# Gate logits in four column strips, gates in whole rows, and two operations moved, in a one-layer vision tower

**Profiler page.** The page is one execution under the profiler, slowest core; times in us unless marked ns, Lnnn a source line. Parts: engine busy times, 40 slices in busy tenths (PEclk is TensorE's granted clock), DMA queues, the critical chain, the costliest instruction groups (busy, mean ns, idle before and its releaser), DMA issues.

```text
span 582.3 us, 10934 instructions
## 1 busy us (share of the span) xinstructions
PE 553.1 (95%) x3020; PEld 271.9 (47%) x3020; DVE 474.9 (82%) x1427; ACT 289.3 (50%) x856; POOL 390.8 (67%) x393
## 2 busy tenths in 40 slices
PE   6889999999999999999999999999999999999995
PEld 5765254444535444453544445354454534444353
DVE  4988989797988979798897979879797996858463
ACT  2575343636555363654536365463536545364461
POOL 1449567693948759394875939588493957859571
PEclk9999999999999999999999999999999998999999
DMA  6100240614326061432605144250524316050301
GB/s 203 38 2 0 52 118 10 127 52 99 87 50 137 8 133 47 95 92 45 143 6 123 58 85 104 38 148 4 113 71 89 81 29 140 2 97 34 64 34 37
DMA packets 113326, 42.15 MB, mean 72 GB/s; under 512 B 100977, under 2 KB 101618, under 8 KB 113138
## 3 DMA queue, kind: packets, MB, share of 16 engines
q1 hardware_dynamic: 112802, 41.14, 30.9%
q10 hardware_dynamic: 432, 0.32, 0.2%
q0 software_dynamic: 32, 0.00, 0.0%
HBM read 25.24 MB, written 16.19 MB: 71 GB/s over the span
## 4 chain that ended last, share of the span: by engine, by line
PE 55%; DVE 21%; ACT 12%; issue 7%; POOL 4%; DMA 1%; POOLq 0%; DVEq 0%; ACTq 0%
PE ps L1266 37%; ACT xn L615 6%; PE py L1279 5%; ACT yn L654 4%; DVE topi L890 3%; PE ps L1224 3%; DVE halves L851 2%; DVE gap L884 2%; PE ps L1198 2%; PE ps L1147 2%; DVE hc L787 2%; DVE top L878 2%; DVE ss L799 2%; DVE ht L915 2%; DVE stats L859 1%
## 5 line engine op out<-in xcount | busy, mean ns | idle before, releaser
L508 POOL TENSOR_TENSOR hg<-rl,gt 128x512 f32<-128x512 f32 x192 | 237.4, 1276 | 14.2 <-ACT rl L664 14.1
L944 DVE SCALAR_TENSOR_TENSOR hg<-ps,nb,gt 128x512 f32<-128x512 f32 x320 | 220.8, 744 | 8.9 <-PE ps L1266 2.2
L1266 PE MATMUL ps<-xs,w1f 64*128 64x512 f32 x1024 | 227.0, 596 | 0.2 <-ACT rl L664 0.2
L1279 PE MATMUL py<-hg,w2s 128*64 128x512 f32 x960 | 211.9, 594 | 0.0
L664 ACT ACTIVATE rl<-ps,b1s 128x512 f32<-128x512 f32 x192 | 131.7, 687 | 106.1 <-PE ps L1266 105.4
L1266 PEld LDWEIGHTS ps<-xs,w1f 64*128 64x128 f32 x1024 | 106.5, 188 | 110.1 <-issue 103.2
L1279 PEld LDWEIGHTS py<-hg,w2s 128*64 128x64 f32 x960 | 67.6, 137 | 130.1 <-issue 128.5
L640 ACT ACTIVATE sq<-yc 128x64 f32<-128x64 f32 x120 | 28.9, 242 | 93.0 <-DVE yc L983 93.0
L491 POOL TENSOR_TENSOR yg<-yn,vectors_sb 128x512 f32<-128x512 f32 x15 | 19.0, 1267 | 68.5 <-ACT yn L654 68.5
L479 POOL TENSOR_TENSOR shift<-nmean,rstd 128x8 f32<-128x8 f32 x16 | 3.3, 204 | 63.4 <-DVE rstd L865 63.4
L615 ACT ACTIVATE xn<-h,shift,rstd 128x64 f32<-128x64 f32 x128 | 44.2, 427 | 1.5 <-POOL shift L479 1.5
(11 more groups left out here) (120 smaller groups left out, 591.1 us busy)
## 6 DMA issues: line engine op xcount, KB each, us to landing
gt<-gates_turned SPq DMA_DIRECT2D x120, 64.0 KB, 2.3
xin<-in_patches SPq DMA_DIRECT2D x16, 256.0 KB, 3.8
y_mem<-y SPq DMA_DIRECT2D x60, 64.0 KB, 2.2
f<-y_mem SPq DMA_DIRECT2D x15, 256.0 KB, 3.4
out<-res SPq DMA_DIRECT2D x15, 256.0 KB, 3.7
x_mem<-x SPq DMA_DIRECT2D x56, 64.0 KB, 2.5
xs<-x_mem SPq DMA_DIRECT2D x14, 256.0 KB, 2.9
tokens_mem<-ht SPq DMA_DIRECT2D x52, 64.0 KB, 2.2
```

The costliest lines, as they stand in the source:

```text
L508: nc.gpsimd.tensor_tensor(hg[g % GRING][:, :], rl[n % RRING][:, :], gt[par][:, tile_of(q)], ALU.mult).then_inc(gated_pool, 1)
L944: nc.vector.scalar_tensor_tensor(hg[g % GRING][:, :], ps[bank_of(g)][:, :], nb1[:, c:c + 1], gt[par][:, tile_of(q)], ALU.max, ALU.mult).th ...
L1266: nc.tensor.matmul(ps[bank_of(g)][:, :], w1f[rows, c * P:(c + 1) * P], xs[par][rows, :], start=True, stop=True).then_inc(s_done, 1)
L1279: last = nc.tensor.matmul(py[tile * C:(tile + 1) * C, :], w2s[:, c * C:(c + 1) * C], hg[(g + tile) % GRING][:, :], start=c == 0, stop=c == ...
```

**Timings so far.**

| what | value |
| --- | --- |
| median of 3 runs | 583.12 us (582.68 to 584.27) |
| the profiled execution | 584.13 us, its span 582.3 us |
| granted PE clock | 0.996 of full speed |
| PE busy | 553.1 us (95%) |
| DVE busy | 474.9 us (82%) |
| POOL busy | 390.8 us (67%) |
| ACT busy | 289.3 us (50%) |
| chain that ended last, by engine | PE 55%, DVE 21%, ACT 12%, issue 7%, POOL 4% |

**Reference program.**

```python
h = einsum('bnk,ek->bne', patches, W) + b + pos_embed            # tokens
h = h + attention(layernorm(h))                                   # linear attention, 8 heads, k and v normalised by head
x = layernorm(h)
gate_logits = x @ gate_w + gate_b                                 # E = 16 experts
topk_vals, topk_idx = top_k(gate_logits, 2)
topk_w = softmax(topk_vals)
hid = relu(einsum('bsh,ehf->bsef', x, w1) + b1)                   # F = 128, all experts are computed
expert_out = einsum('bsef,efh->bseh', hid, w2) + b2
y = x + sum_over_two(topk_w * chosen(expert_out))
out = h + layernorm(y) * gamma + beta
```

**Patch.** The logits of batches 1 to 15 are computed the other way round: the gate weights (32 columns, two token blocks' 16 experts) are the stationary side and the tokens move, so that the four products write four strips of 32 partitions. ACT adds the gate bias, a column now, from PSUM to PSUM, and DVE transposes the result in 32x32 blocks into `logit`. Thereby the order of the gates changes: POOL writes them in plain order, their transpose leaves in one transfer of whole rows instead of four, and they come back in pieces of 512 B instead of 4 KB; all readers of `gt` use the view `gates_of`. Apart from that, DVE's transpose of the tokens (`turn_tokens_32`) moves from before the statistics to after `normalise_heads`, POOL's `add_beta` from the end of its step to before `shift_again`, and SP's token transfers behind the gates' and the output's.

```diff
@@ -269,6 +271,12 @@
             if value > 0:
                 eng.wait_ge(s, value)
 
+        def pairs(buf):
+            return buf[:, :].rearrange("p (j q) -> p j q", q=P)
+
+        def gates_of(par, tile, first=0, last=TT):
+            return gt[par][:, :].rearrange("p (j n q) -> p n j q", n=TILES, q=P)[:, tile, first:last]
+
         def bank_of(g):
             return g % STEP % BANKS
...
@@ -317,18 +325,15 @@
 
                 sp.wait_ge(gates32_ready, k)
                 wait(sp, gates_in, UN * 16 * (k - 1))
-                for a in range(P // 32):
-                    sp.dma_start(gates_turned[:, 32 * a:32 * (a + 1)].rearrange("(b i) j -> i b j", i=32),
-                                 gates32[32 * a:32 * (a + 1), :].rearrange("i (b j) -> i b j", j=32)
-                                 ).then_inc(gates_out, 16)
+                sp.dma_start(gates_turned[:, :], gates32[:, :]).then_inc(gates_out, 16)
 
             def gates_from_memory(k, par):
 
-                sp.wait_ge(gates_out, P // 32 * 16 * k)
+                sp.wait_ge(gates_out, 16 * k)
                 wait(sp, y_pairs, CHUNKS * (k - 1))
                 for u in range(UN):
-                    sp.dma_start(gt[par][u * NE:(u + 1) * NE, :],
-                                 gates_turned.rearrange("(e t) j -> e (t j)", t=T)).then_inc(gates_in, 16)
+                    sp.dma_start(gt[par][u * NE:(u + 1) * NE, :].rearrange("e (t q) -> e t q", t=T),
+                                 gates_turned.rearrange("(t e) q -> e t q", t=T)).then_inc(gates_in, 16)
 
             def rows_to_memory(mem, pieces, out_sem):
...
@@ -391,16 +396,16 @@
                     load(s + 4, par)
                 if has(s + 1):
                     gates_to_memory(s + 1)
-                if has(s + 3):
-                    tokens_to_memory(s + 3)
                 if has(s + 1):
                     gates_from_memory(s + 1, 1 - par)
                 if has(s + 3):
-                    tokens_from_memory(s + 3)
+                    tokens_to_memory(s + 3)
                 if has(s + 2):
                     x_to_memory(s + 2)
                 if has(s + 1):
                     y_to_memory(s)
+                if has(s + 3):
+                    tokens_from_memory(s + 3)
                 if has(s + 2):
                     x_from_memory(s + 2, par)
                 if has(s + 1):
...
@@ -466,11 +471,14 @@
                 nc.gpsimd.tensor_tensor(experts(gat2), experts(hit2), per_block(wt2, NE),
                                         ALU.mult).then_inc(gats_ready, 1)
                 pool.wait_ge(gats_ready, 2 * k + 2)
-                def by_place(buf):
-                    return buf[:, :].rearrange("p (j n e) -> p j n e", n=TILES, e=NE)
-
-                nc.gpsimd.tensor_tensor(gates[:, :].rearrange("p (e n j) -> p j n e", n=TILES, j=TT),
-                                        by_place(gat1), by_place(gat2), ALU.add).then_inc(gates_ready, 1)
+                if k == 0:
+                    def by_place(buf):
+                        return buf[:, :].rearrange("p (j n e) -> p j n e", n=TILES, e=NE)
+
+                    nc.gpsimd.tensor_tensor(gates[:, :].rearrange("p (e n j) -> p j n e", n=TILES, j=TT),
+                                            by_place(gat1), by_place(gat2), ALU.add).then_inc(gates_ready, 1)
+                else:
+                    nc.gpsimd.tensor_tensor(gates[:, :], gat1[:, :], gat2[:, :], ALU.add).then_inc(gates_ready, 1)
 
             def shift_again(k):
                 pool.wait_ge(rstd2_ready, k + 1)
...
@@ -505,7 +513,7 @@
                     pool.wait_ge(g_copied, 2)
                 else:
                     pool.wait_ge(gates_in, UN * 16 * s)
-                nc.gpsimd.tensor_tensor(hg[g % GRING][:, :], rl[n % RRING][:, :], gt[par][:, tile_of(q)],
+                nc.gpsimd.tensor_tensor(pairs(hg[g % GRING]), pairs(rl[n % RRING]), gates_of(par, q % TILES),
                                         ALU.mult).then_inc(gated_pool, 1)
 
             def bias_products():
...
@@ -544,12 +552,11 @@
                 if has(s + 3):
                     center_tokens(s + 3)
                 if has(s + 2):
+                    add_beta(s + 2)
                     shift_again(s + 2)
                 if has(s - 1):
                     times_gamma(s - 1)
                     add_residual(s - 1)
-                if has(s + 2):
-                    add_beta(s + 2)
 
             pipeline(step)
...
@@ -631,8 +638,13 @@
             def copy_gates(k, par, half):
                 act.wait_ge(g_turned, 2 * k + half + 1)
                 wait(act, y_pairs, CHUNKS * (k - 1))
-                nc.scalar.activation(gt[par][:, half * W:(half + 1) * W], ps[2 + half][:, :],
-                                     ACT.Copy).then_inc(g_copied, 1)
+                nc.scalar.activation(gates_of(par, half), pairs(ps[2 + half]), ACT.Copy).then_inc(g_copied, 1)
+
+            def add_gate_bias_rows(k):
+
+                act.wait_ge(logits_done, k + 1)
+                nc.scalar.activation(ps[4][:, P:2 * P], ps[4][:, 0:P], ACT.Identity,
+                                     bias=gbias_rows).then_inc(biased_ready, 1)
 
             def square_last(k):
                 act.wait_ge(yc_ready, k + 1)
...
@@ -713,6 +725,8 @@
                             relu(s, q)
                 if s == 0:
                     copy_x(1, 1, bank=1)
+                if has(s + 1):
+                    add_gate_bias_rows(s + 1)
                 if has(s - 1):
                     square_last(s - 1)
                     root_last(s - 1)
...
@@ -872,6 +886,11 @@
                 nc.vector.tensor_tensor(experts(logit), ps[4][:, 0:T * NE].rearrange("p (t e) -> p t e", e=NE),
                                         over_blocks(gbias, NE), ALU.add).then_inc(logit_ready, 1)
 
+            def turn_logits_32(k):
+
+                dve.wait_ge(biased_ready, k)
+                nc.vector.transpose(logit[:, :], ps[4][:, P:2 * P]).then_inc(logit_ready, 1)
+
             def top_values(k):
                 dve.wait_ge(logit_ready, k + 1)
                 for t in range(T):
...
@@ -941,9 +960,8 @@
                     dve.wait_ge(gates_in, UN * 16 * s)
                 if s == 0 and q == 0:
                     dve.wait_ge(nb1_ready, 1)
-                nc.vector.scalar_tensor_tensor(hg[g % GRING][:, :], ps[bank_of(g)][:, :], nb1[:, c:c + 1],
-                                               gt[par][:, tile_of(q)], ALU.max,
-                                               ALU.mult).then_inc(gated_dve, 1)
+                nc.vector.scalar_tensor_tensor(pairs(hg[g % GRING]), pairs(ps[bank_of(g)]), nb1[:, c:c + 1],
+                                               gates_of(par, q % TILES), ALU.max, ALU.mult).then_inc(gated_dve, 1)
 
             def by_chunk(buf):
                 return buf[:, :].rearrange("p (n c) -> p n c", c=C)
...
@@ -1055,7 +1073,7 @@
                         if not on_pool(q):
                             gate_chunk(s, par, q)
                 if has(s + 1):
-                    add_gate_bias(s + 1)
+                    turn_logits_32(s + 1)
                 if has(s + 2):
                     scale_attention(s + 2, par)
                 if has(s + 1):
...
@@ -1076,7 +1094,6 @@
                     turn_gates_32(s + 1)
                 if has(s + 3):
                     center_heads(s + 3)
-                    turn_tokens_32(s + 3)
                 if has(s + 2):
                     statistics(s + 2, 0)
                     statistics(s + 2, 1)
...
@@ -1095,6 +1112,7 @@
                     head_denominators(s + 3)
                     invert_heads(s + 3)
                     normalise_heads(s + 3)
+                    turn_tokens_32(s + 3)
                 if has(s + 2):
                     turn_x_32(s + 2)
                 if has(s + 1):
...
@@ -1220,9 +1238,15 @@
                     pe.wait_ge(ffn_in, 3 * 16)
                 x_in_place(k)
                 bank_after_slot(k - 1, 25)
-                for j in range(TT):
-                    last = nc.tensor.matmul(ps[4][:, 2 * j * NE:2 * (j + 1) * NE], xs[par][:, j * P:(j + 1) * P],
-                                            gw2[:, :], start=True, stop=True)
+                if k == 0:
+                    for j in range(TT):
+                        last = nc.tensor.matmul(ps[4][:, 2 * j * NE:2 * (j + 1) * NE], xs[par][:, j * P:(j + 1) * P],
+                                                gw2[:, :], start=True, stop=True)
+                else:
+                    for j in range(TT):
+                        last = nc.tensor.matmul(ps[4][2 * j * NE:2 * (j + 1) * NE, 0:P], gw2[:, :],
+                                                xs[par][:, j * P:(j + 1) * P], start=True, stop=True,
+                                                skip_group_check=True)
                 last.then_inc(logits_done, 1)
 
             def turn_gates(k, half):
...
@@ -1284,7 +1308,7 @@
                         pe.wait_ge(out_weights, 2)
```

(15 more changed lines are left out.)

**After the run.** New time over old: 0.9752, so faster.

| what | before | after |
| --- | --- | --- |
| median | 583.69 us (582.68 to 584.31, 4 runs) | 568.83 us (568.72 to 570.13, 4 runs) |
| ratio | 1 | 0.9752, 95% interval 0.973 to 0.9774 |
| the profiled execution, its span | 584.13 us, 582.3 us | 568.82 us, 567.0 us |
| a middle step, hidden product to hidden product | 34.15 us | 33.15 us |

The account below looks back on a forecast made before the run. PE and a chain through DVE, POOL and ACT were taken to bind the middle steps together. The chain's 1.2 us over 13 steps gives 15.6 us, less some 0.6 us for collisions: 568 us, from 561 to 578.

Parts of the forecast that it names:

- PE and the chain bind together: Middle steps: nearly always busy PE and a DVE, POOL, ACT chain both bind; PE waits about 0.9 us a step.
- PE's own room: PE in middle steps: wait gone, 0.9 us, plus 0.5 us from the logits, could give 1.4 us a step.
- The logits' cost on PE: Logits on PE, 1.01 us a step before, estimated at 0.3 to 0.6 us with four strips.
- The token transpose: DVE, ahead of the statistics: moved behind normalise_heads into idle time, it takes 0.70 us a step off the chain.
- DVE's wait for the attention and add_beta's place: DVE's wait goes and POOL's gating is no longer delayed; these overlap, counted once as 0.4 us a step.
- Plain gates on POOL: POOL working on gates in plain order: 0.1 us a step off the chain.
- The strided views of the gates: Reading gates through strided views, priced at nothing because it lies off the binding path.
- The sum of 1.2 us a step: Chain's gain in middle steps: 0.70 + 0.4 + 0.1 us, less than PE can follow.
- the 0.6 us set aside for collisions: Over the whole run: some 0.6 us of the gain lost to new collisions.
- The way to a slower time: DVE's center_heads also waits for POOL's moved add_beta, 1.33 us a step, giving about 585 us; slower had chance 0.08.

**Why the prediction came out near the time, and where its steps were off.**

The time was forecast at 568 us and is 568.83 us. Main cause of the gain: a chain of DVE, POOL and ACT work set the length of each middle step, and the two moves shortened it; the turned logits gave PE the room to follow. Moves alone brought 583.78 us to 574.49 us, the logits and gates alone only to 581.59 us, both together to 568.83 us. With the moves alone PE became the bound (its wait for ACT's copy of the Gram matrix fell from 0.88 to 0.32 us a step, ACT began to wait for PE, and 91% of the chain that ended last lay on PE), and from there the logits were worth 5.7 us; without the moves the step stayed at 34.15 us and PE's wait grew to 1.34 us.

- That PE and the chain bind together, and that PE's saving counts only if the chain shortens too: held, by those numbers.
- PE's own room, put at 1.4 us a step since its wait was taken to vanish: too high, without harm. With the moves alone the wait in the middle steps stopped at 0.31 us, from 0.96, which with 0.55 us of saved logits makes some 1.2 us, an estimate from these two. The chain gave 1.00 us, so it stayed the shorter of the two, as forecast, and after PE still waits 0.48 us a step.
- The logits' cost on PE, estimated at 0.3 to 0.6 us: measured 0.36 us from their first product to the attention's, against 0.91 us before. The Trainium skill's page "TensorEngine Tiling (Array Packing)", section Performance Considerations, advises to swap the moving and the stationary side where the moving one has 32 columns and then to split the array into four column tiles. The trace agrees in direction: PE was held 2.5 times shorter, with four tiles.
- The token transpose, counted at its whole 0.70 us: 0.58 us a step, measured by adding this move (with SP's order) to the logits, and the same with add_beta moved too. The statistics had started 0.62 us after the transpose, not 0.70 us, and without it in front they took 1.10 instead of 1.06 us, with add_beta beside them or not.
- DVE's wait for the attention and add_beta's place, counted once as 0.4 us: the size was right, but the reason put first was wrong. The wait, 0.38 us a step, vanished with the logits and gates changed alone, and the step kept its length, since the chain goes on behind POOL's residual addition, which starts when POOL's own gating ends: DVE's gap operation, a difference of eight numbers a partition, started earlier, stretched from 1.09 to 1.56 us and ended 0.03 us behind that addition, as before. Moving add_beta out of the way of that gating brought 0.42 us on top of the logits.
- Plain gates on POOL, 0.1 us: nothing, POOL's last operation on them takes 0.46 against 0.47 us.
- The strided views of the gates, priced at nothing: held. POOL's gating of a step takes 14.81 against 14.80 us, DVE's 14.23 against 14.22.
- The sum of 1.2 us a step was too high; it is 1.00 us. Two mis-sized terms make the difference, the transpose by 0.12 us and the plain gates by 0.1 us. Thirteen steps at 1.0 us give 13 us, not 15.6, and the 0.6 us set aside for collisions did not cover that. What brought the total back to 14.9 us lay outside the steps that were counted. The spans of the two traced executions differ by 15.3 us: the thirteen steps 0 to 12, those in which PE waits for the copy, give 12.96 (of which steps 2 to 12 give 11.04), step 13 gives 2.24, step 14 gives 0.65, and 0.55 us are lost again at the start and the end. In step 13, 1.70 us are a lower clock of PE in the traced execution of before, which has nothing to do with the terms forecast. That the forecast came within 1 us of the time is thus in part luck, an error that others offset.
- The way to a slower time, add_beta holding up DVE's center_heads: it did not happen. center_heads takes 1.28 us beside 1.27 before; it is add_beta that stretches, from a mean of 1.31 to 1.645 us, in POOL's idle time. The Trainium skill's page "SBUF — State Buffer", section Who interferes with whom, says that a DVE operation with two SBUF inputs and a GpSimd one that reads SBUF exclude each other, and that whichever issues first keeps the other out. The gap operation agrees: 1.15 us after, and 1.56 us with the logits and gates changed alone, for eight elements a partition beside POOL's addition, against 0.17 us where POOL does nothing; who goes next is not always the one that issued first, as the last section shows.

Not tried apart: the turned products and the gates in whole rows, which ran together only; and SP's order of the token transfers, which always went with the token transpose. In the middle of all six traces (280 to 345 us) no transfer stands on the chain that ended last.

**What to carry to other kernels.**

Where two resources bind together, find which one waits at the handover, and shorten the other first, the one that is waited for: a saving on the side that waits turns into more wait, here 0.55 us a step saved on PE and 0.54 us more wait (from 0.96 to 1.50 us in the middle steps). A wait that ends earlier gains nothing if the next operation takes its turn behind another engine's queue; look one link further, here at POOL's gating ahead of its addition. Work that nobody waits for soon (an output's bias, a transpose for the next step) belongs in an engine's idle stretch, not in front of what the chain needs.

**What the hardware showed beyond that.**

In three of the six traces the hidden product of step 13 takes 15.70 instead of 14.00 us. The windows of that stretch on PE, before (us, PE busy, granted clock, DMA share, GB/s):

```profile
486.00:487.00 1.00, 1.00 (x4) 0.50 0.78 121
487.00:488.00 1.00, 1.00 (x4) 0.50 0.67 104
...
489.00:490.00 1.00, 1.00 (x8) 1.00 0.68 106
...
484.50:500.30 15.80, 15.80 (x67) 0.89 0.43 99
```

and after, where it does not happen:

```profile
472.10:486.10 14.00, 14.00 (x69) 1.00 0.50 116
```

PE runs at the lower of its two levels, 1.2 GHz, for somewhat over 3 us, soon after the hidden product starts and with PE busy throughout, and 1.70 us are lost. Ahead of it PE had waited 0.96 us and then 0.31 us for ACT in that step; with the logits and gates changed alone it waited 1.53 and 0.31 us there and the clock stayed at 1.00, so the length of these waits alone does not decide it. The slow stretch also shows in the traces of the two kernels with the logits and one move each. What sets it off stays open. Executions of one kernel seem to differ in it: the kernel with add_beta alone put back took 575.05 and 575.09 us in two executions at a mean granted clock of 0.994, and 572.83 and 573.29 us in two at 0.997. So a trace of one execution does not show that a kernel always or never has this stretch; for the executions without a trace only that mean is known.

The second observation is who goes first when DVE and POOL exclude each other. After the change, DVE's center_heads (1.28 us, its start recorded at 295.99) waits for POOL's center_tokens (ends at 296.72) and then runs, although POOL's next, add_beta, follows without a pause (296.68) and takes 1.73 us; the gap operation with the logits and gates changed alone starts 0.26 us ahead of POOL's addition, while the gating still runs, and ends 0.03 us behind the addition. Why the one gets in between and the other does not is open.
